# Decoder block on one core: low-rank product in column halves, last norm on ScalarE, GpSimd's order in the last steps, query weights loaded ahead of the tokens

## The diff under test

Four things are changed.

1. The rank-2 product of a sequence was two instructions over all 1376 columns, behind the fourth quarter and at the head of the next round. It is now four instructions over 688 columns each: two behind the second quarter, two behind the fourth. The four partial results lie in four columns that are multiplied with a doubled b2 (`KT` grows by 2 rows).
2. The last norm of sequences 0 to 6: VectorE's `bn_stats`, `bn_aggr` and addition of epsilon are left out, and GpSimd's pass over the 512 columns too. The last residual sum also gives its row sum; ScalarE squares the centred row with an accumulator, GpSimd works out three columns of one number, and ScalarE applies them. Sequence 7 keeps the old way.
3. GpSimd's order around the last attention steps: the low parts of w1 and w3, the first norms and the sums of 128-column chunks change places; the chunk sums of a sequence come up to one step earlier. GpSimd's part of the last norm comes one round earlier. VectorE's splits of the feed-forward biases move too.
4. The queue loads the query weights of the second group before x, the norm weights and the output weights of the first group.

```diff
-            sp.dma_start(acc[:, :, :], t["x"]).then_inc(in_rest, 16)
...
+            for m in range(HPG):
+                load_q(1, m)
             sp.wait_ge(dve_x, 2 * NC)
+            sp.dma_start(acc[:, :, :], t["x"]).then_inc(in_rest, 16)
             sp.dma_start(qw[:, :], t["qw"]).then_inc(in_rest, 16)
             sp.dma_start(kw[:, :], t["kw"]).then_inc(in_rest, 16)
             for h in O_ORDER:
                 load_o(0, h)
-            for m in range(HPG):
-                load_q(1, m)
...
+            def last_squares(b):
+
+                act.wait_ge(ff_y, b + 1)
+                need(act, l3_sq, b)
+                act.activation(sq[:, :], acc[:, b, :], ACT.Square, bias=rowsum[:, b:b + 1], scale=-float(D),
+                               accum_out=sqsum[:, b:b + 1]).then_inc(l3_sq, 1)
+
+            def last_apply(b):
+                act.wait_ge(l3_nm, b + 1)
+                act.activation(acc[:, b, :], acc[:, b, :], ACT.Identity, bias=nmr[:, b:b + 1],
+                               scale=rstd[:, b:b + 1]).then_inc(l3_ok[0], 1)
...
-            def lora_two(b):
-
-                dve.wait_ge(ff_mid, 4 * (b + 1))
+            def lora_two(b, half):
+
+                dve.wait_ge(ff_mid, 4 * b + 2 * half + 2)
...
                 for i in range(2):
-                    need(dve, ff_dot, 2 * b + i)
-                    dve.tensor_tensor_reduce(junk[:, :], mid[:, b % 2], a2b[:, i], LORA, 0.0, ALU.mult, ALU.add,
-                                             hs[:, b % 2, QF + i:QF + i + 1]).then_inc(ff_dot, 1)
+                    n = 2 * half + i
+                    need(dve, ff_dot, 4 * b + n - 1)
+                    dve.tensor_tensor_reduce(junk[:, i * FH:(i + 1) * FH], mid[:, b % 2, cols], a2b[:, i, cols], LORA, 0.0,
+                                             ALU.mult, ALU.add, hs[:, b % 2, QF + n:QF + n + 1]).then_inc(ff_dot, 1)
...
             def last_sum(b):
                 dve.wait_ge(down_done, b + 1)
-                dve.tensor_tensor(acc[:, b, :], ps[:, B_DOWN, :], acc[:, b, :], ALU.add).then_inc(ff_y, 1)
+                dve.tensor_tensor_reduce(acc[:, b, :], ps[:, B_DOWN, :], acc[:, b, :], 1.0, 0.0, ALU.add, ALU.add,
+                                         rowsum[:, b:b + 1]).then_inc(ff_y, 1)
...
             for b in range(1, B):
                 c = b + X2_LATE - 1
-                lora_two(b - 1)
-                gated(b, 0)
                 if b >= 2:
                     last_sum(b - 2)
+                gated(b, 0)
                 gated(b, 1)
                 low_hidden(b - 1)
                 if c < B:
                     take_xs(c)
+                lora_two(b, 0)
                 gated(b, 2)
-                if b >= 2:
-                    last_stats(b - 2)
                 gated(b, 3)
                 if c < B:
                     lora_low(c)
-            lora_two(B - 1)
+                lora_two(b, 1)
...
             def last_norm(b):
+                if b < B - 1:
+                    pool.wait_ge(l3_sq, b + 1)
+                    pool.tensor_scalar(ve[:, b:b + 1], sqsum[:, b:b + 1], 1.0 / D ** 3, LN_EPS, ALU.mult, ALU.add).then_inc(l3_ve, 1)
                 pool.wait_ge(l3_ve, b + 1)
                 pool.tensor_tensor(rstd[:, b:b + 1], ve[:, b:b + 1], mhalf[:, 0:1], ALU.pow).then_inc(l3_rs, 1)
                 if b < B - 1:
                     pool.wait_ge(l3_rs, b + 1)
-                    pool.tensor_scalar(acc[:, b, :], acc[:, b, :], mv[:, b, 0:1], rstd[:, b:b + 1],
-                                       ALU.subtract, ALU.mult).then_inc(l3_ok[0], 1)
+                    pool.tensor_scalar(nmr[:, b:b + 1], rowsum[:, b:b + 1], rstd[:, b:b + 1], -1.0 / D,
+                                       ALU.mult, ALU.mult).then_inc(l3_nm, 1)
...
+                if peeled(g) and s == TAIL - 1:
+                    split_wg(0)
                 if live(g, b, 0):
                     normalise(1, s)
...
                 if s == TAIL:
                     sum_chunks(0)
-                    norm_apply(1, 2)
+                    split_wg(1)
                     normalise(1, s)
                     query_scale(g, b)
+                    sum_chunks(1)
+                    norm_apply(1, 2)
                 elif s < STEPS:
-                    if c == 1:
-                        sum_chunks(1)
-                        sum_chunks(2)
                     normalise(1, s)
+                    sum_chunks(c + 1)
                     norm_apply(1, c + 2)
                 elif s == STEPS:
-                    sum_chunks(3)
                     sum_chunks(4)
                     norm_apply(1, 5)
+                    sum_chunks(5)
                 else:
-                    sum_chunks(5)
                     sum_quarters(0, 1)
```

More of the change, by code:

```diff
@@ L45 @@
 QF = FF // 4
-KT = (128, 128, QF - 256 + 2)
+KT = (128, 128, QF - 256 + 4)
+FH = FF // 2
 LORA = 0.5
@@ L108, in build @@
         rstd = alloc(top, "rstd", [P, B])
+        rowsum = alloc(top, "rowsum", [P, B])
+        sqsum = alloc(top, "sqsum", [P, B])
+        nmr = alloc(top, "nmr", [P, B])
         qw = alloc(top, "qw", [P, 1])
@@ L194, in build @@
         hsH = alloc(top, "hsH", [P, 2, 3, P], F32R)
-        gap("gap2", 896 + 20480)
+        gap("gap2", 896 + 20480 - 2048)
+        sq = alloc(top, "sq", [P, D])
         raw13 = ExitStack()
@@ L238, in build @@
         l3_bn, l3_mv, l3_ve, l3_rs, out_ok = (sem(n) for n in ("l3_bn", "l3_mv", "l3_ve", "l3_rs", "out_ok"))
-        l3_ok = pair("l3_ok")
+        l3_sq, l3_nm, l3_ok = sem("l3_sq"), sem("l3_nm"), pair("l3_ok")
         def steps(eng, first, second, tail):
@@ L672, in turn_hidden @@
                 pe.wait_ge(ff_hs, 3 * (b + 1))
-                pe.wait_ge(ff_dot, 2 * (b + 1))
+                pe.wait_ge(ff_dot, 4 * (b + 1))
                 if b == 0:
@@ L1036, in _ @@
                     take_x2(c)
+                if b >= 2:
+                    last_squares(b - 2)
                 silu(b, 2)
                 silu(b, 3)
+                if b >= 2:
+                    last_apply(b - 2)
                 if c < B:
                     lora_high(c)
+            last_squares(B - 2)
             high_hidden(B - 1)
+            last_apply(B - 2)
         @block.vector
@@ L1095, in gated @@
                                   ALU.mult).then_inc(ff_mid, 1)
-            def lora_two(b):
-                dve.wait_ge(ff_mid, 4 * (b + 1))
+            def lora_two(b, half):
+                dve.wait_ge(ff_mid, 4 * b + 2 * half + 2)
                 need(dve, hid_done, b - 1)
-                if b == 0:
+                if b == 0 and half == 0:
                     dve.wait_ge(in_a2, 16)
+                cols = slice(half * FH, (half + 1) * FH)
                 for i in range(2):
-                    need(dve, ff_dot, 2 * b + i)
-                    dve.tensor_tensor_reduce(junk[:, :], mid[:, b % 2], a2b[:, i], LORA, 0.0, ALU.mult, ALU.add,
-                                             hs[:, b % 2, QF + i:QF + i + 1]).then_inc(ff_dot, 1)
+                    n = 2 * half + i
+                    need(dve, ff_dot, 4 * b + n - 1)
+                    dve.tensor_tensor_reduce(junk[:, i * FH:(i + 1) * FH], mid[:, b % 2, cols], a2b[:, i, cols], LORA, 0.0,
+                                             ALU.mult, ALU.add, hs[:, b % 2, QF + n:QF + n + 1]).then_inc(ff_dot, 1)
             def low_hidden(b):
@@ L1118, in last_stats @@
                 dve.bn_stats(bn6[:, b, :], acc[:, b, :]).then_inc(l3_bn, 1)
-                dve.wait_ge(l3_bn, b + 1)
+                dve.wait_ge(l3_bn, 1)
                 dve.bn_aggr(mv[:, b, :], bn6[:, b, :]).then_inc(l3_mv, 1)
-                dve.wait_ge(l3_mv, b + 1)
+                dve.wait_ge(l3_mv, 1)
+                dve.wait_ge(l3_ve, B - 1)
                 dve.tensor_scalar(ve[:, b:b + 1], mv[:, b, 1:2], LN_EPS, None, ALU.add).then_inc(l3_ve, 1)
@@ L1326, in tail @@
                     query_sums(g, b)
+                if s >= STEPS - 1 and s <= STEPS:
+                    split_b13(s - STEPS + 1)
                 if s < STEPS:
                     inverse_sums(1, s)
-                if s == STEPS:
-                    split_b13(0)
                 if s - 1 < STEPS:
@@ L1336, in tail @@
                     take_xs(s - TAIL)
-                if s == STEPS:
-                    split_b13(1)
-                if s <= STEPS:
                     residual(1, g, b)
@@ L1343, in tail @@
                     gated(0, 1)
+                    lora_two(0, 0)
                     residual(1, g, b)
@@ L1349, in tail @@
                     lora_low(X2_LATE - 1)
+                    lora_two(0, 1)
             def split_x(n):
@@ L1381, in _ @@
                     lora_low(c)
-            lora_two(B - 1)
+                lora_two(b, 1)
             last_sum(B - 2)
-            last_stats(B - 2)
             low_hidden(B - 1)
@@ L1407, in split_wo, with split_wg @@
                     low(woL[:, h], rawko[:, h * D:(h + 1) * D], woH[:, h]).then_inc(pool_wo, 1)
```

(15 more changed lines are left out.)

## The computation

```python
x = _layernorm(x + _L0_attn_ref(x, w_qkv, w_o))            # 32 heads, 8 key heads, causal, alibi-like bias
x = _layernorm(x + _L0_xattn_ref(x, ctx, Wq, Wk, Wv, Wo))  # keys of context and x, rms norm of q and k
x = _layernorm(x + _L0_ffn_ref(x, ...))

def _L0_ffn_ref(x, w1q, a1, b1, w3q, a3, b3, w2q, a2, b2):
    def _qlora_linear(x, wq, A, B):       # wq has a quarter of the columns
        w = jnp.tile(wq, (1, 4))
        return x @ w.T + (x @ A.T @ B.T) * 0.5     # rank 2
    gate = jax.nn.silu(_qlora_linear(x, w1q, a1, b1))
    up = _qlora_linear(x, w3q, a3, b3)
    return _qlora_linear(gate * up, w2q, a2, b2)   # 1376 hidden columns
```

## Baseline

| | |
|---|---|
| time before, median of 3 | 1410.56 us (1409.19 to 1411.0) |
| profiled execution: its own time | 1411.36 us |
| profiled execution: its span | 1409.6 us |
| TensorE busy | 1367.6 us (97%) |
| VectorE busy | 1043.0 us (74%) |
| ScalarE busy | 834.3 us (59%) |
| GpSimd busy | 616.0 us (44%) |
| mean granted TensorE clock | 0.991 |

### Profiler output for the unedited kernel

One profiled execution on the slowest core, in us unless ns is written; L12 is line 12 of the kernel. 1 busy time (PEld: TensorE's weight loads), 2 busy tenths in 40 slices (PEclk: granted clock), 3 DMA queues, 4 the chain that ended last, 5 costly groups with the idle time before them and its releaser, 6 DMA issues.

```text
span 1409.6 us, 25934 instructions
## 1 busy us (share of the span) xinstructions
PE 1367.6 (97%) x7826; PEld 1198.7 (85%) x7826; DVE 1043.0 (74%) x1869; ACT 834.3 (59%) x2865; POOL 616.0 (44%) x940
## 2 busy tenths in 40 slices
PE   8899999999999999999999999999999999998896
PEld 7788888888888887878888888888888888886785
DVE  5777777777777778777777787777767778676686
ACT  4545554555555565577676776766767667666331
POOL 1313131313132237664453553544545444366767
PEclk9999999999999999999999999999999999999998
DMA  7242433333334243466666666766666666664001
GB/s 239 75 129 82 127 89 112 89 112 91 114 92 112 89 142 111 139 196 194 192 206 189 191 191 191 205 190 185 199 195 198 190 186 197 190 197 173 1 16 45
DMA packets 162806, 206.54 MB, mean 147 GB/s; under 512 B 18336, under 2 KB 115104, under 8 KB 162336
## 3 DMA queue, kind: packets, MB, share of 16 engines
q1 hardware_dynamic: 162720, 205.63, 49.8%
HBM read 129.53 MB, written 76.02 MB: 146 GB/s over the span
## 4 chain that ended last, share of the span: by engine, by line
PE 83%; POOL 5%; DVE 5%; issue 3%; ACT 2%; DMA 2%; SPq 0%; POOLq 0%; ACTq 0%
PE ps L610 22%; PE ps L535 17%; PE ps L513 11%; PE ps L496 11%; PE ps L595 9%; PE ps L569 6%; PE ps L562 3%; POOL pr L1415 1%; PE ps L662 1%; PE ps L564 1%; ACT pr L845 1%; POOL hs L1446 1%; DMA rawq<-in_wq 1%; DVE PL L1047 1%; POOL acc L1453 1%
## 5 line engine op out<-in xcount | busy, mean ns | idle before, releaser
L1413 POOL TENSOR_TENSOR pr<-pr,rsum 128x128 f32<-128x128 f32 (+1 forms) x128 | 65.6, 512 | 666.2 <-DVE rsum L1144 666.2
L610 PE MATMUL ps<-woH,OH 128*128 128x512 f32 x512 | 202.6, 396 | 2.0 <-DVE OL L1047 1.4
L845 ACT ACTIVATE pr<-ps,nbias,qsc 128x256 f32<-128x256 f32 x256 | 141.4, 562 | 105.8 <-DVE nbias L1266 103.1
L610 PE MATMUL ps<-woL,OH 128*128 128x512 f32 x512 | 201.2, 393 | 0.0
L610 PE MATMUL ps<-woH,OL 128*128 128x512 f32 x512 | 200.3, 391 | 0.0
L778 ACT ACTIVATE OH<-ps 128x512 fp32r<-128x512 f32 x128 | 76.8, 600 | 161.8 <-PE ps L595 161.7
L1415 POOL TENSOR_SCALAR pr<-pr,rsum 128x128 f32<-128x128 f32 (+1 forms) x384 | 171.2, 463 | 0.0
L1173 DVE STREAM_TRANSPOSE pT<-pr 128x512 f32<-128x512 f32 (+1 forms) x125 | 121.4, 971 | 50.2 <-POOL pr L1415 50.2
L535 PE MATMUL ps<-wkH,xH 128*128 128x256 f32 x512 | 149.9, 293 | 0.7 <-DVE VL L1047 0.7
L535 PE MATMUL ps<-wkH,xL 128*128 128x256 f32 x512 | 144.6, 282 | 0.0
L535 PE MATMUL ps<-wkL,xH 128*128 128x256 f32 x512 | 144.6, 282 | 0.0
(11 more groups left out here) (161 smaller groups left out, 4192.7 us busy)
## 6 DMA issues: line engine op xcount, KB each, us to landing
turned_p<-pT SPq DMA_DIRECT2D x244, 128.0 KB, 2.4
PT<-turned_p SPq DMA_DIRECT2D x61, 512.0 KB, 3.6
turned_qk<-qkT SPq DMA_DIRECT2D x256, 96.0 KB, 2.0
QKt<-turned_qk SPq DMA_DIRECT2D x64, 384.0 KB, 3.8
rawq<-in_wq SPq DMA_DIRECT2D x64, 256.0 KB, 3.4
rawko<-in_wo SPq DMA_DIRECT2D x64, 256.0 KB, 4.1
turned_p<-pT SPq DMA_DIRECT2D x256, 64.0 KB, 1.8
PT<-turned_p SPq DMA_DIRECT2D x64, 256.0 KB, 2.7
```

Of the source, the lines that this page charges most:

```text
L610: mm = pe.matmul(ps[:, B_Y, :], l, r, start=n == 0 and i == 0, stop=n == HPG - 1 and i == 2)
L845: x = act.activation(pr[:, h, :].rearrange("p (j k r) -> p k j r", j=2, k=4), keys, ACT.Exp, bias=nbias[:, h:h + 1], scale=qsc[:, b % 2, h ...
```

## Expected

The prediction took TensorE, busy for 97% of the span, as the bound, with gains where its waits go away: 3.5 + 4.5 + 7 = 15 us off 1410.6, so 1395.5 us, with a range of 1389 to 1402 us.

## On the chip

Run time went down by 0.95%.

The changed kernel takes 1396.82 us (median of 4, 1396.23 to 1398.05) against 1410.63 us (1409.19 to 1411.0) for the kernel before: 13.8 us less, ratio 0.9905 with a 95% interval of 0.9888 to 0.9922. The forecast was 1395.5 us in a range of 1389 to 1402 us. The profiled execution took 1396.23 us, with a span of 1394.4 us.

The account below looks back on a forecast made before the run.

Parts of the forecast that it names:

- three terms: Gains from TensorE's shorter waits: 3.5 us at the start, 4.5 us in the last attention steps, 7 us in the feed-forward rounds.
- The loads: Start of the kernel: second group's query weights loaded first shorten TensorE's 4.0 us wait for a key block; 3.5 us won.
- GpSimd's order: Last attention steps: chunk sums put first cut TensorE's 7.8 us wait for them; 4.5 us back, the rest stays.
- The feed-forward rounds: TensorE's waits for sums of quarters shrink: 7 us, as 2.5 in rounds, 2.5 at last transpose, 2 around the second.
- which has room: Feed-forward rounds: GpSimd's 2.8 us norm ahead of the fourth quarter goes to ScalarE, said to have room for it.
- about 8 us was forecast: Feed-forward round: falls from 8.8 us to about 8, near TensorE's own work and VectorE's; 2.5 us over the rounds.
- The last transpose: End of the feed-forward rounds: sooner by about 2 us through VectorE and 3.5 us through GpSimd; 2.5 us counted.
- The 2 us forecast for the second transpose: Feed-forward rounds: 2 us of the 7 us gain was expected around the second transpose.
- The other side: Feed-forward rounds: ScalarE's norm waits for GpSimd ahead of its gates, VectorE has more instructions; time could end at 1424 us.
- a disaster: Seven feed-forward rounds each take 2.5 us more and the reordered steps give nothing: 1424 us; slower by over 0.2%, chance 0.02.
- the likeliest case: Whole kernel: 15 us less, 1395.5 us; chance of faster by over 0.2% given as 0.95.

## Review

### Why the total was right and two of its three terms were not

The main cause of the 13.8 us is GpSimd's new order in the last attention steps: put alone into the kernel before, it took 8.7 us off (1410.65 to 1401.91 us). The load order alone took 3.5 us off, and the whole feed-forward part 2.1 us. The three sum to 14.3 us against the 13.8 us measured for all together. These are differences of medians; the intervals of the ratios are 4.8 to 9.5 us for the order, 1.4 to 4.2 us for the loads and 0 to 2.7 us for the feed-forward part. The forecast was 3.5 + 4.5 + 7 = 15 us. That the total held is luck: an error of 4.2 us one way met one of 4.9 us the other way.

- **The loads, forecast 3.5 us, measured 3.5 us.** The step was: TensorE waits 4.0 us for a key block, because ScalarE's program stands at a split of the second group's query weights, which the queue loads behind x, the norm weights and the output weights. The chain of the kernel before has it (start, us, what):

```profile
21.27 10.60 DMA rawq<-in_wq
31.89 0.64 ACT wqH L778
```

  With these weights first the wait fell to 1.5 us, and the transfer no longer stands in the chain. The mechanism held. Of the wait only 2.5 us went; the rest of the 3.5 us may be the clock, since TensorE's stretch at 1.2 GHz behind this wait, from 35 to 50 us, is 3.4, 3.4, 3.4 and 6.8 us in the traces of four kernels with the weights first and 6.8, 6.8, 6.8 and 10.2 us in those of four with them last. The forecast had no term for that, and the interval (1.4 to 4.2 us) is too wide to show its size.

- **GpSimd's order, forecast 4.5 us, measured 8.7 us.** TensorE waited 7.8 us for chunk sums, and the forecast was that 4.5 us of it would go. 5.7 us of it went (7.8 to 2.1 us with the order alone). The rest of the error is a term that the sum did not have: TensorE's clock. In the traced execution of the kernel before, at the end of each of the two waits, 4.6 and 3.2 us long, a stretch at 1.2 GHz began, of 6.8 and of 3.4 us, in which 512-column matmuls were placed about 0.43 us apart in place of 0.23 us. With the waits short the clock stayed at 2.4 GHz at both places, in all four kernels that have the new order. That this is worth time by itself was shown by filling the same two waits with 58 idle transposes: the sums came no sooner, the clock stayed up, and the kernel took 2.8 us less (1407.89 us). The mean granted clock rose with it, from 0.9903 in 25 executions of the kernel before to 0.9927 in ten of the filled one, by an estimate 3.4 us; in the four of the new order alone it is 0.9923, by the same estimate 2.8 us. So 5.7 us of waits and about 3 us of clock make up the 8.7 us. The clock does not fall alike in every execution: two more kernels with the same two waits have one trace each, with 3.4 us at 1.2 GHz behind the first wait and none behind the second. The Trainium skill ("TensorE: Matmul & The Clock Gate", What's actually happening) says that the throttled state is the default and that activity releases it; this case's traces agree, with a granted clock of 0.66 and 0.83 in the 10 us windows behind the two waits of the kernel before and 1.00 where they were filled. The profile of the kernel before had the sign of it: the forecast read the waits and passed over the granted clock of the same stretch.

- **The feed-forward rounds, forecast 7 us, measured 2.1 us.** The step that failed was that a wait of TensorE for GpSimd (8.8 us over five transposes) goes away when the 2.8 us pass ahead of the fourth quarter moves to ScalarE, "which has room". ScalarE has room in time, but not in its order. What moved away left three dependent one-column instructions on GpSimd (0.70, 1.07 and 0.28 us in a late round), and ScalarE's application of the norm waits for them in front of the next round's first gate. ScalarE stood there for 19.4 us, over seven sequences. TensorE's wait was replaced by a ring through ScalarE, VectorE and GpSimd of 8.45 us, where the round had taken 8.8 us and about 8 us was forecast. In two of the three early rounds the norm also holds back the copy for a later sequence's rank-2 input, and these grew by 1.0 us in sum (the first, in which no norm is applied yet, by 0.3 us); the four late ones shrank by 1.4 us. Nearly all that the feed-forward part gained, put alone into the kernel before, came ahead of the first transpose of the sums, where TensorE's wait fell from 2.23 to 0.96 us. Moving that one ScalarE instruction behind the gate, with no other edit, took the two early rounds from 9.7 and 9.9 us to 9.0 and 8.9 us, the late ones to 8.0 us and the kernel to 1393.76 us, and so gave back 3 us of the missing 5.

- **The last transpose, forecast 2.5 us.** Its wait fell from 3.6 to 2.7 us. The rank-2 half did its part, but GpSimd still had its small columns, 2.2 us from the first to the end of the third, ahead of the last sum of quarters, where it had a reciprocal root of 0.56 us and a pass of 3.37 us. The 2 us forecast for the second transpose did not come at all: its distance from the first one grew from 10.89 to 11.15 us.

- **The other side.** The forecast named the right obstacle, ScalarE's norm ahead of its gates and waiting for GpSimd, as the way in which the kernel might be slower, but priced it only as a disaster (2.5 us more a round) and left it out of the likeliest case. It was no rare case: in the changed kernel ScalarE waited before every one of the seven norms.

What stays open: the clock's share at the start of the kernel. Its eight traces point to a gain from the load order, but no run filled that wait alone, and how the clock falls differs between executions. Open too is why the remaining 2 us of the feed-forward term did not come after the norm was moved behind the gate: TensorE's waits for GpSimd's sums of quarters still come to 5.9 us in that kernel.

### What to carry to other kernels

- A wait of TensorE costs its length and, if the clock falls behind it, half of the stretch at 1.2 GHz as well (here about 3 us for two waits of 7.8 us together); the fall differs between executions, so look at more than one trace. Read the granted clock of the window after each wait of some microseconds before you price it.
- When work moves to an engine with idle time, ask which instruction of that engine it stands in front of, and what it waits for there. Work whose result only a store wants belongs behind whatever TensorE's next round needs; here one instruction moved by one place was worth 3 us, more than the whole part it belonged to (2.0 us).
- Check a sum of gains by its terms. This forecast was within 1.3 us of the measured time with one term half its size and one more than three times too large.

### What the hardware showed that was not expected

One-column instructions on GpSimd are not cheap and not constant. In the changed kernel the addition of epsilon took 0.69 us and the reciprocal root 1.07 us while VectorE ran its rank-2 instructions, and 0.19 and 0.55 us for sequence 6, when VectorE had no rank-2 instruction left. From GpSimd's timeline of the changed kernel (start, us, instruction, idle before it and its releaser), first beside VectorE's work, then alone:

```profile
1354.83 0.69 POOL L1478 TENSOR_SCALAR ve<-sqsum 128x1 f32<-128x1 f32 x1
1355.61 1.07 POOL L1480 TENSOR_TENSOR rstd<-ve,mhalf 128x1 f32<-128x1 f32 x1
1356.78 0.27 POOL L1483 TENSOR_SCALAR nmr<-rowsum,rstd 128x1 f32<-128x1 f32 x1
...
1384.04 0.19 POOL L1478 TENSOR_SCALAR ve<-sqsum 128x1 f32<-128x1 f32 x1 [0.78 <-ACT sq L843]
1384.31 0.55 POOL L1480 TENSOR_TENSOR rstd<-ve,mhalf 128x1 f32<-128x1 f32 x1
```

It goes both ways: VectorE's half of a rank-2 product took 0.79 us alone and 1.28 us when GpSimd added a quarter, and the 512-column pass of the kernel before took 2.08 us with no rank-2 product beside it and 3.37 us with one. The Trainium skill ("SBUF — State Buffer", Who interferes with whom) says that a VectorE instruction with two inputs in SBUF contends with a GpSimd instruction that reads SBUF, since its second input comes through the read interface that both share, and that this sharing is an exclusive lock. These durations agree with that; no run here took one of the two away to show that nothing else is at work. Halving the rank-2 instructions did not make their sum smaller: 32 of them with a mean of 1084 ns were 33.6 us busy, where 16 with a mean of 1887 ns had been 30.2 us.
